# A mixture-of-experts layer that computes only the two experts chosen for each batch, instead of all three

## The chip, the core and the metric

The kernel is one program on one core of a Trainium2 chip. The core has five engines that run side by side, each through its own list of instructions in a fixed order: TensorE (PE in the profile, PEld for its weight loads), VectorE (DVE), ScalarE (ACT), GpSimd (POOL) and SyncE (SP, which here only issues DMAs). They meet through semaphores. The metric is the device time of one execution in microseconds, the median of several runs.

## The reference

Eight layers are added to `x` (8 batches of 128 tokens, width 512) one after another, each computed from a layer norm of `x`. Only the fourth, `_L1_ffn_ref`, and its two neighbours matter here. Cut to its core:

```python
def _L1_ffn_ref(h, gate_w, gate_b, w1, b1, w2, b2):       # h = layernorm(x), (8, 128, 512)
    text_strength = mean(|h[:, 38:, :]|, axis=(1, 2)); vision_strength = mean(|h[:, :38, :]|, axis=(1, 2))
    modality_ratio = text_strength / (vision_strength + 1e-08)          # one number per batch
    gate_scores = softmax(concat([h, modality_ratio]) @ gate_w + gate_b)   # 3 experts per token
    top_val, top_idx = top_k(gate_scores, 2); top_val = top_val / (sum(top_val) + 1e-08)
    pre = einsum('bsd,edf->ebsf', h, w1) + b1             # 3 experts, 512 x 512 each
    act = stack([tanh(pre[0]), gelu(pre[1]), silu(pre[2])])
    expert_out = einsum('ebsf,efd->ebsd', act, w2) + b2
    for i in range(2):
        j = top_idx[:, 0, i]                              # the choice of token 0 serves the whole batch
        moe_out = moe_out + top_val[..., i:i + 1] * expert_out[j, batch_idx]
    return moe_out
```

The experts that a batch uses are those of its first token, so of the three experts' outputs of a batch one is never used. The weights `top_val` are each token's own. Before it stands a grouped attention with rotary positions (32 heads, 8 groups of 4), after it an attention by autocorrelation.

## The kernel before

**Layout.** `x` stays on the chip as `x[128 tokens, batch, 512]`. A product in high precision is made by `split_product` (L38 to L46): both operands are split into a high part of type fp32r and a low rest, and three matmuls high x high, high x low, low x high accumulate (in the trace these are the lines L44, L45, L46). A product of plain f32 operands is one matmul instruction, which the trace shows as two records.

**Grouped attention** (`grouped_attention`, L884) runs over 8 groups `g` and in each over 8 steps `b`, one per batch. In a step PE makes the scores (L1080), projects queries for a later step, transposes the probabilities (L150), multiplies them with the values (L1118) and makes the output product of the step before (`output`, L44 to L46 on `a_wo`, `a_oT`). ACT does the exponentials (L1162), copies `a_probT` (L1174) and the high part `a_oT` (L1179); DVE masks, reduces, normalises, adds to `x` (L1241), and takes the row statistics of the next layer norm (L121, L122). In the last group there is nothing left to project, and the mixture's first steps are placed in steps 4 to 7: normalised rows (`normalise`, L144) are turned by PE (`turn_row`), copied by ACT (`copy_row`, L1417), their low part taken by DVE (`x_low`), sums of absolute values taken by ACT (`row_norm`, L1424), and weight matrices split by ACT (`high_part`, L1433) and POOL (`low_chunks`).

**The mixture** (`mixture_of_experts`, L1457, with class `Mixture`) computes all three experts for all tokens. Its step is `n` = 2 x expert + half of the tokens, six in all. `first_product` makes 4 chunks of 4 x 3 matmuls of 512 columns, `activations` (L1553, L1558) applies the expert's function with its bias and takes the high part, `act_lows` the low part on DVE, `second_product` makes 4 rows of 4 x 3 matmuls, and `add` on DVE adds the bias `b2` (L1660) and the output (L1663), each times a weight per token that is zero for the expert not chosen. PE runs one first product ahead of the second one. The gate, a split product of 4 rows (24 matmuls on `f_gw`), and about 35 small DVE operations, run at the start. The order on every engine is written out by hand; nothing is scheduled.

**After it** `autocorrelation` begins, in another block of the program.

## Time and profile before

| | |
|---|---|
| runs | 1267.77 us median of 3 (1265.22 to 1268.68) |
| profiled execution | 1267.1 us; its span in the trace 1265.3 us |
| PE busy | 1169.9 us, 92% of the span |
| DVE busy | 894.7 us, 71% |
| ACT busy | 417.3 us, 33% |
| POOL busy | 491.3 us, 39% |
| mean granted TensorE clock | 0.978 |
| last group of attention, steps 4 to 7 | about 815 to 859 us |
| mixture | about 859 to 1000 us, then the next block |

How to read it: all times of the trace count from the start of the span. The busy share of PE is an average over stages; what a change of one stage is worth has to be read in that stage, from what PE waits for there. A matmul's own duration includes its latency, and matmuls overlap; what one costs in a row of many is the distance between two starts.

### The profile page before, as it was taken

Reading aid. Unit: us, or ns where it says so; the run is one execution under the profiler, and the core shown is the slowest. Engines: PE = TensorE matmul, PEld = TensorE weight load, DVE = VectorE, ACT = ScalarE, POOL = GpSimd, SP = SyncE. Lnnn points to the kernel's source line nnn. Section 1 sums busy time; section 2 is a strip of 40 time slices with the busy share of each in tenths; the row PEclk is TensorE's granted clock in tenths of the full one; section 3 lists DMA queues with packets and bytes.
Section 4 is the critical chain, followed back from the end, with each engine's and each line's share of the span. In section 5 each row is a group of like instructions: output and inputs, shape, how many; then the busy total and the mean of one; then the engine's idle time right before and its main releaser. Section 6 shows DMA issues by size and latency. Waiting matters only on the chain. (4 is left out here: it accounts for less than half of the span.)

```text
span 1265.3 us, 17399 instructions
## 1 busy us (share of the span) xinstructions
PE 1169.9 (92%) x5816; PEld 843.8 (67%) x5816; DVE 894.7 (71%) x1561; ACT 417.3 (33%) x1122; POOL 491.3 (39%) x463
## 2 busy tenths in 40 slices
PE   5999888899999999999999999979999889998886
PEld 4876635677877777777778777756788555544543
DVE  5588556777777767677767777765653678848996
ACT  4341202222322233223223222354332144411554
POOL 3282624644344444444344334223120213364552
PEclk9999989999999999999999999999999999998998
DMA  6001501101101010011101100203010210000001
GB/s 243 1 1 56 204 0 34 50 26 30 37 27 34 25 41 25 25 33 31 36 25 33 33 25 14 100 1 130 35 67 1 88 41 1 1 0 1 1 2 67
DMA packets 23769, 51.34 MB, mean 41 GB/s; under 512 B 4321, under 2 KB 5346, under 8 KB 22306
## 3 DMA queue, kind: packets, MB, share of 16 engines
q1 hardware_dynamic: 23714, 50.63, 12.1%
q8 instruction: 32, 0.52, 0.2%
q14 instruction: 23, 0.19, 0.0%
HBM read 48.52 MB, written 2.10 MB: 40 GB/s over the span
## 5 line engine op out<-in xcount | busy, mean ns | idle before, releaser
L978 POOL TENSOR_TENSOR a_qT<-a_turned 128x512 f32<-128x512 f32 x64 | 81.4, 1272 | 271.0 <-DVE a_turned L1233 271.0
L1162 ACT ACTIVATE a_prob<-ps,a_bias 128x128 f32<-128x128 f32 x256 | 90.5, 366 | 173.5 <-DVE a_bias L1265 173.5
L44 PE MATMUL ps<-a_xT,a_wq 128*128 128x512 f32 x320 | 138.2, 432 | 4.5 <-issue 4.3
L46 PE MATMUL ps<-a_xT,a_wq 128*128 128x512 f32 x320 | 127.2, 397 | 0.0
L45 PE MATMUL ps<-a_xT,a_wq 128*128 128x512 f32 x320 | 126.9, 397 | 0.0
L1258 DVE COPY_PREDICATED ps<-a_mask,a_fill 128x512 f32<-128x512 int32 x64 | 72.1, 1127 | 67.9 <-issue 66.1
L44 PE MATMUL ps<-a_wo,a_oT 128*128 (+1 forms) x256 | 112.0, 438 | 2.8 <-issue 1.5
L127 POOL TENSOR_SCALAR varpe<-meanvar 128x1 f32<-128x1 f32 x64 | 30.8, 481 | 187.2 <-DVE meanvar L122 187.2
L46 PE MATMUL ps<-a_wo,a_oT 128*128 (+1 forms) x256 | 101.4, 396 | 0.0
L45 PE MATMUL ps<-a_wo,a_oT 128*128 (+1 forms) x256 | 100.3, 392 | 0.0
L1080 PEld LDWEIGHTS ps<-a_kT,a_qT 128*128 128x128 f32 x512 | 66.2, 193 | 41.9 <-issue 38.9
L1080 PE MATMUL ps<-a_kT,a_qT 128*128 128x128 f32 x512 | 69.5, 280 | 7.0 <-POOL a_qT L978 6.8
L44 PEld LDWEIGHTS ps<-a_xT,a_wq 128*128 128x128 f32 x320 | 61.3, 192 | 20.0 <-issue 8.5
L1179 ACT CAST a_oT<-ps 128x512 fp32r<-128x512 f32 x64 | 37.4, 585 | 105.2 <-PE ps L1118 105.2
L1241 DVE TENSOR_TENSOR x<-x,ps 128x512 f32<-128x512 f32 x64 | 44.0, 688 | 38.9 <-PE ps L46 38.8
L45 PEld LDWEIGHTS ps<-a_xT,a_wq 128*128 128x128 f32 x320 | 61.2, 191 | 14.5 <-issue 3.8
L1054 PEld LDWEIGHTS ps<-a_wv,ctxT 128*128 128x128 f32 x512 | 67.0, 191 | 5.4
L46 PEld LDWEIGHTS ps<-a_xT,a_wq 128*128 128x128 f32 x320 | 61.1, 191 | 13.6
L1174 ACT COPY a_probT<-ps 128x512 f32<-128x512 f32 x64 | 37.6, 587 | 95.3 <-PE ps L150 95.3
L1054 PE MATMUL ps<-a_wv,ctxT 128*128 (+1 forms) x512 | 67.4, 275 | 0.0
L1231 DVE TENSOR_TENSOR a_turned<-ps,a_tables 128x512 f32<-128x512 f32 x80 | 54.7, 684 | 16.5 <-PE ps L1044 15.0
L1118 PE MATMUL ps<-a_probT,a_v 128*128 128x512 f32 x128 | 65.4, 592 | 0.7 <-ACT a_probT L1174 0.7
(327 smaller groups left out, 2767.2 us busy)
## 6 DMA issues: line engine op xcount, KB each, us to landing
a_piece<-in_a_wq SPq DMA_DIRECT2D x32, 256.0 KB, 2.6
a_piece<-in_a_wo SPq DMA_DIRECT2D x32, 256.0 KB, 3.0
ctxT<-in_ctxT SPq DMA_DIRECT2D x5, 1024.0 KB, 7.6
ctxT<-in_f_w SPq DMA_DIRECT2D x4, 1024.0 KB, 7.5
x<-in_x SPq DMA_DIRECT2D x8, 256.0 KB, 8.5
f_w<-in_f_w SPq DMA_DIRECT2D x2, 1024.0 KB, 6.9
a_wk<-in_a_wk SPq DMA_DIRECT2D x8, 256.0 KB, 2.6
a_wv<-in_a_wv SPq DMA_DIRECT2D x1, 2048.0 KB, 9.9
```

Of the source, the lines that this page charges most:

```text
L44: nc.tensor.matmul(out, weights[HI], moving[HI], start=first, stop=False)
L45: nc.tensor.matmul(out, weights[HI], moving[LO], start=False, stop=False)
L46: return nc.tensor.matmul(out, weights[LO], moving[HI], start=False, stop=last)
L978: nc.gpsimd.tensor_tensor(dst, turned[:, slot, 0, :], turned[:, slot, 1, :], ALU.add)\
L1054: last = nc.tensor.matmul(ps[:, V_BANK, 0:HD], k.ctxT[:, c, b * P:(b + 1) * P], wv[:, g, c, :], start=c == 0, stop=c == C - 1)
L1080: last = nc.tensor.matmul(bank[:, h * P:(h + 1) * P], qT[:, h, b * P:(b + 1) * P], kT[:, b * P:(b + 1) * P], start=True, stop=True)
L1118: nc.tensor.matmul(ps[:, OT_BANK, :], v[:, b, :], probT[:, b % 2, :], start=True, stop=True)\
L1162: nc.scalar.activation(prob[:, slot, h, :], bank[:, h * P:(h + 1) * P], ACT.Exp, bias=bias[:, slot, h:h + 1], scale=scale, accum_out=total ...
L1174: nc.scalar.copy(probT[:, slot, :], ps[:, PT_BANK, :]).then_inc(S["pt_copied"], 1)
L1231: nc.vector.tensor_tensor(turned[:, slot, 0, :], bank, cos[:, tok], ALU.mult)
L1241: nc.vector.tensor_tensor(k.x[:, b, :], k.x[:, b, :], ps[:, Y_BANK + b % 2, :], ALU.add)\
L1258: nc.vector.copy_predicated(scores, hidden[:, b, :].unsqueeze(1).to_broadcast([P, R, P]), fill[:, :].unsqueeze(1).to_broadcast([P, R, P])) ...
```

## The change

- The mixture now works in 16 units `u`, one for each batch and each of the batch's two chosen experts: `unit(u)` gives the batch `u // 8 * 4 + u % 4` and the slot. Slot 1 is "expert 2 or, where that is not chosen, expert 0", slot 0 is "expert 1 or expert 0". Units 0 to 3 are slot 1 of batches 0 to 3, units 4 to 7 slot 0 of them, units 8 to 15 the same for batches 4 to 7.
- The first product is made of plain f32 operands, 16 matmuls of 128 columns per unit; the expert's `w1` is first copied (ACT, 128 x 2048) from the three loaded ones, with an address from a register, into one of two buffers `f1_w1_of` (unit 1 into a spare one). `x_low` is gone.
- The second product is a split product of 12 matmuls of 512 columns per unit that read `w2` at an address from a register (all three `w2` stay loaded and split, 12 chunks by POOL; before it split six matrices).
- Between them a unit goes DVE `bias`, ACT `activate` (Tanh with scale 1 or 0 for "is expert 0", and Gelu or Silu with scale 1 or 0 for "is the other"), DVE `mix` (sum of the two), ACT `act_high`, DVE `act_low`. DVE then finishes unit u-2 (`add_out`, and row statistics if it is the batch's second unit).
- The gate is made in two halves of four batches. The logits are f32 matmuls of 4 columns, 4 per row, 32 in all. The first half is computed inside step 6 of attention's last group (`front`, `ranks`, `masks` on DVE, `means` and `first_rows` on PE), its choices are read into registers by ACT in step 6 and by PE after first product 2; the second half runs in units 0 to 6. A read of eight values is one instruction (`TENSOR_LOAD`) per engine and half.
- First products 0 and 1 are made in step 7 and just behind it, where before chunks 0 and 1 of the first product stood.
- Loads: `w1` and `b2` go into the place of attention's key and value weights once the last rotation is done, `w2` first into `ctxT`.

The core of the diff:

```diff
@@ grouped_attention, PE, last group
+            if not project and b == 6:
+                for row in range(4):
+                    m.logits(pe, row)
             for row in turned_rows:
                 ...
                 m.turn_row(pe, row)
+            if not project and b == 6:
+                m.means(pe, 0)
+                m.first_rows(pe, 0)
             if not project and b == NB - 1:
-                pe.wait_ge(S["v_copied"], G * NB)
-                m.first_product(pe, 0, [0])
+                m.first_product(pe, 0)
...
-        m.first_product(pe, 0, [1])
+        m.logits(pe, 4)
+        m.logits(pe, 5)
+        m.first_product(pe, 1)
         output(G - 1, NB - 1, range(R))
@@ grouped_attention, ACT, step of the last group
             if not project and b in TURNED_IN:
                 ...
+            if not project and b in (5, 6):
+                m.high_part(act, b - 5)
+            if not project and b == NB - 1:
+                m.copy_first(act, 1, m.expert[m.unit(1)])
             act.wait_ge(S["pt_ready"], t + 1)
             ...
-            if not project and b in (5, 6):
-                m.high_part(act, b - 5)
+            if not project and b == 6:
+                m.row_norm(act, 4)
+                m.expert = m.read_picked(nc.scalar, 0)
+                m.copy_first(act, 0, m.expert[m.unit(0)])
+            if not project and b == NB - 1:
+                m.high_part(act, 2)
+                m.gate_exp(act, 0)
+                m.row_norm(act, 5)
@@ class Mixture
+    def copy_first(self, act, u, expert):
+        ...
+            act.wait_ge(S["pre_ready"], u - 1)
+        ...
+        self.k.nc.scalar.copy(self.w1_buffer(u), self.w1[:, expert, :, :]).then_inc(S["w1_copied"], 1)
+    def first_product(self, pe, u):
+        ...
+            pe.wait_ge(S["mixed"], u - 2)
+        pe.wait_ge(k.xt_copied, NB * 3 + max(b, 3) + 1)
+        pe.wait_ge(S["w1_copied"], u + 1)
+        ...
+    def second_product(self, pe, u, expert):
+        ...
+        pe.wait_ge(S["act_low"], u + 1)
+        for f in range(C):
+            last = split_product(k.nc, k.ps[:, self.OUT_BANKS[u % 3], :], [self.act_T[:, u % 2, part, f, :] for part in (HI, LO)],
+                                 [self.w2[:, expert, part, f, :] for part in (HI, LO)], f == 0, f == C - 1)
+    def activate(self, act, u):
+        ...
+        sc.activation(self.k.ps[:, self.PRE_BANKS[u % 3], :], z, ACT.Tanh, scale=self.low[:, b, s:s + 1])\
+          .then_inc(self.S["acted"], 1)
+        sc.activation(z, z, self.LATER[s], scale=self.pick[:, b, s:s + 1]).then_inc(self.S["acted"], 1)
@@ mixture_of_experts, PE
+        m.turn_row(pe, 6)
+        m.first_product(pe, 2)
+        expert = m.read_picked(nc.tensor, 0)
+        for u in range(NU):
+            m.second_product(pe, u, expert[m.unit(u)])
+            if u == 0:
+                m.turn_row(pe, 7)
+            if u + 3 < NU:
+                m.first_product(pe, u + 3)
+            if u == 0:
+                m.logits(pe, 6)
+                m.logits(pe, 7)
+                m.means(pe, 1)
+            if u == 1:
+                m.first_rows(pe, 1)
+            if u == 6:
+                expert.update(m.read_picked(nc.tensor, 1))
@@ mixture_of_experts, ACT
+        for u in range(NU):
+            m.activate(act, u)
+            if u == 0:
+                m.copy_row(act, 6)
+            m.act_high(act, u)
+            if u == 6:
+                expert.update(m.read_picked(nc.scalar, 1))
+            if u + 2 < NU:
+                m.copy_first(act, u + 2, expert[m.unit(u + 2)])
+            if u == 0:
+                m.row_norm(act, 6)
+                m.copy_row(act, 7)
+                m.row_norm(act, 7)
+            if u == 4:
+                m.gate_exp(act, 1)
@@ mixture_of_experts, DVE
+        for u in range(NU):
+            m.bias(dve, u)
+            if u in biased:
+                m.add_b2(dve, link, biased[u], (0, 1))
+            m.mix(dve, u)
+            if u in biased:
+                m.add_b2(dve, link, biased[u], (2,))
+            m.act_low(dve, u)
+            if u == 0:
+                m.normalise(dve, 7)
+                m.weights(dve, link, 0)
+            if u == 3:
+                m.front(dve, link, 1)
+            if u == 5:
+                m.ranks(dve, link, 1)
+                m.masks(dve, link, 1)
+            if u == 6:
+                m.weights(dve, link, 1)
+            if u >= 2:
+                m.finish(dve, link, u - 2)
```

`biased` holds the units 1 to 4 and 8 to 11.

What this does to the order of ACT's instructions in the last two steps of attention (a_prob: exponentials, a_probT and a_oT: the two copies PE waits for; f_norms: the row norms; cast to a_wq, a_wo or f_w: a high part of a weight matrix). Before, steps 6 and 7:

```order
L1162 ACTIVATE a_prob,a_total<-ps,a_bias 128x128 x4
L1417 CAST a_xT<-ps 128x4x128
L1174 COPY a_probT<-ps 128x512
L1424 ACTIVATE a_wv,f_norms<-xn 128x512
L1179 CAST a_oT<-ps 128x512
L1433 CAST a_wo<-ctxT 128x2048
L1162 ACTIVATE a_prob,a_total<-ps,a_bias 128x128 x4
L1417 CAST a_xT<-ps 128x4x128
L1174 COPY a_probT<-ps 128x512
L1424 ACTIVATE a_wk,f_norms<-xn 128x512
L1179 CAST a_oT<-ps 128x512
```

And now, from behind the row copy of step 6 to step 7's copy of a_probT:

```order
L1457 CAST f_w<-ctxT 128x2048
L1203 COPY a_probT<-ps 128x512
L1206 CAST a_oT<-ps 128x512
L1487 ACTIVATE f_dump,f_norms<-xn 128x512
L1525 TENSOR_LOAD f_chosen
L1633 ISA
L1633 COPY f_w_of<-f_w 128x2048
L1185 ACTIVATE a_prob,a_total<-ps,a_bias 128x128 x4
L1480 COPY f_xT<-ps 128x2x2x128
L1633 ISA
L1633 COPY a_tables<-f_w 128x2048
L1203 COPY a_probT<-ps 128x512
```

The register read and the first weight copy now stand ahead of step 7's exponentials, a second weight copy ahead of its a_probT, and step 6's high part ahead of its a_probT.

The start of the mixture on ACT. Before (f_act is the high part of an activation):

```order
L1424 ACTIVATE a_wv,f_norms<-xn 128x512
L1553 ACTIVATE a_turned<-ps,f_b 128x512
L1558 CAST f_act<-a_turned 128x512
L1553 ACTIVATE a_turned<-ps,f_b 128x512
L1558 CAST f_act<-a_turned 128x512
```

Now, unit 0 and the beginning of unit 1 (f_z is the unit's activation, f_w_of the copied weights):

```order
L1685 ACTIVATE ps<-f_z,f_low 128x512
L1687 ACT_TABLE_LOAD
L1687 ACTIVATE f_z<-f_z,f_pick 128x512
L1480 COPY f_xT<-ps 128x2x2x128
L1697 CAST f_act<-f_z 128x512
L1633 ISA
L1633 COPY f_w_of<-f_w 128x2048
L1487 ACTIVATE f_dump,f_norms<-xn 128x512
L1480 COPY f_xT<-ps 128x2x2x128
L1487 ACTIVATE f_dump,f_norms<-xn 128x512
L1685 ACTIVATE ps<-f_z,f_low 128x512
```

Every unit now has two functions and a copy of 2048 columns, and the weights of first product 2 come behind the whole of unit 0. Table loads stand in units 0, 4, 8 and 12, and two around the second gate's exponential, behind unit 4 and in unit 5 (before: two in the whole mixture).

## Rows read from the trace of the kernel before

**Rows 1.** Stretches: span; busy of PE, PEld, DVE, ACT, POOL; clock; DMA share, GB/s

```profile
859.20:878.50 19.30, 16.17 (x80) 10.21 (x78) 9.51 (x18) 7.87 (x13) 5.99 (x5) 1.00 0.40 151
878.50:998.70 120.20, 118.56 (x519) 96.76 (x517) 72.53 (x112) 34.41 (x46) 24.77 (x17) 1.00 0.10 37
```

**Rows 2.** PE in order of time: start, duration, line, count of records; f32 products of 128 columns

```profile
763.28 1.05 PE L1054 MATMUL ps<-a_wv,ctxT 128*128 x8
764.09 0.47 PE L44 MATMUL ps<-a_wo,a_oT 128*128 x1
...
1034.16 0.39 PE L1782 MATMUL ps<-a_tables,a_prod 128*128 128x128 f32 x2
1034.39 0.39 PE L1783 MATMUL ps<-a_tables,a_prod 128*128 128x128 f32 x2
```

**Rows 3.** PE in order of time: f32 products of fewer columns (four of 68)

```profile
143.34 1.01 PE L675 MATMUL ps<-f_ag,f_xT 128*128 128x68 f32 x8
144.19 3.65 PE L685 MATMUL ps<-f_w,f_xT 128*128 128x512 f32 x8
```

**Rows 4.** PE in order of time: steps 6 and 7 of attention's last group, mixture's last matmul

```profile
837.63 0.66 PE L150 MATMUL ps<-ident,xn 128*128 128x128 f32 x4 [2.24 <-DVE xn L144]
...
842.03 1.02 PE L1118 MATMUL ps<-a_probT,a_v 128*128 128x512 f32 x2
...
852.86 1.02 PE L1118 MATMUL ps<-a_probT,a_v 128*128 128x512 f32 x2
...
859.21 0.60 PE L150 MATMUL ps<-ident,xn 128*128 128x128 f32 x4
...
998.24 0.39 PE L46 MATMUL ps<-a_wo,f_act 128*128 128x512 f32 x1
```

**Rows 5.** The stretch after that wait, PE alone: span, busy, granted clock, DMA

```profile
838.00:841.00 3.00, 2.66 (x11) 0.59 0.00 0
```

**Rows 6.** ACT in order of time: start, duration, line

```profile
832.82 1.90 ACT L1433 CAST a_wq<-ctxT 128x2048 fp32r<-128x2048 f32 x1
...
851.67 0.59 ACT L1174 COPY a_probT<-ps 128x512 f32<-128x512 f32 x1 [2.61 <-PE ps L150]
...
855.02 0.68 ACT L1553 ACTIVATE a_turned<-ps,f_b 128x512 f32<-128x512 f32 x1
855.73 0.62 ACT L1558 CAST f_act<-a_turned 128x512 fp32r<-128x512 f32 x1
...
903.71 0.62 ACT L1558 CAST f_act<-a_turned 128x512 fp32r<-128x512 f32 x1
...
1009.88 0.58 ACT L1853 COPY a_corr<-ps 128x512 f32<-128x512 f32 x1 [4.07 <-PE ps L1783]
1010.54 1.28 ACT L1859 ACT_TABLE_LOAD   x1
1011.84 1.28 ACT L1859 ACTIVATE a_exp<-a_corr,a_negmax 128x128 f32<-128x128 f32 x4
```

**Rows 7.** DVE in order of time: start, duration, line

```profile
884.40 0.17 DVE L1629 TENSOR_TENSOR f_one<-f_one,f_prob 128x8 f32<-128x8 f32 x1
884.61 0.17 DVE L1630 TENSOR_TENSOR f_one<-f_one 128x8 f32<-128x8 f32 x1
...
904.43 0.69 DVE L56 TENSOR_TENSOR f_act<-a_turned,f_act 128x512 fp32r<-128x512 f32 x1 [2.63 <-ACT f_act L1558]
...
979.51 0.75 DVE L1663 SCALAR_TENSOR_TENSOR x<-ps,f_weight,x 128x512 f32<-128x512 f32 x1
980.30 0.69 DVE L121 BATCH_NORM_STATS2 stats<-x 128x6 f32<-128x512 f32 x1
981.03 0.18 DVE L122 BATCH_NORM_AGGREGATE meanvar<-stats 128x2 f32<-128x6 f32 x1
...
1000.25 0.18 DVE L122 BATCH_NORM_AGGREGATE meanvar<-stats 128x2 f32<-128x6 f32 x1
```

**Rows 8.** DMA issues: tile, count, KB, us to landing; a small load

```profile
f_row<-in_f_row SPq DMA_DIRECT2D x1, 64.0 KB, 1.8
```

More of the change, by code:

```diff
@@ L1272, in step @@
                     m.normalise(dve, row)
+            if early and b == 6:
+                m.front(dve, last, 0)
+            if early and b == NB - 1:
+                m.masks(dve, last, 0)
             if before(g, b) and not early:
@@ L1282, in step @@
                 turn(next_g, half, h)
-            if last and b in TURNED_IN:
-                for row in TURNED_IN[b]:
-                    m.x_low(dve, row)
+            if early and b == 6:
+                m.ranks(dve, last, 0)
             if before(g, b):
@@ L1360, in __init__ @@
-        self.whole_loaded = [k.sem(f"f1_whole{n}_loaded") for n in range(self.SLOTS)]
+        self.one = k.sb(ctx, "f1_one", [P, 10, NG])
+        self.pair = k.sb(ctx, "f1_pair", [P, 2, NG])
+        self.row = k.sb(ctx, "f1_row", [P, NG, NE])
+        self.more = k.sb(ctx, "f1_more", [P, NG, NE])
+        self.rank = k.sb(ctx, "f1_rank", [P, NB, NE])
+        self.weight = k.sb(ctx, "f1_weight", [P, NB, NE])
+        self.second = k.sb(ctx, "f1_second", [P, NG, NE])
+        self.low = k.sb(ctx, "f1_low", [P, NB, 2])
@@ L1362, in load_small, with late_tiles, unit @@
+        self.whole_loaded = [k.sem(f"f1_whole{n}_loaded") for n in range(2)]
+    def late_tiles(self):
+        k = self.k
+        with ExitStack() as over:
+            self.act_T = k.sb(over, "f1_act", [P, 2, 2, C, P], F32R)
+            self.z = k.sb(over, "f1_z", [P, 2, D])
+            self.w1_of = k.sb(over, "f1_w1_of", [P, 2, C, D])
+    @staticmethod
+    def unit(u):
+        return u // 8 * 4 + u % 4, 1 - u // 4 % 2
     def load_small(self, sp):
         k = self.k
-        k.load(sp, "f1_gw", self.gw_whole[:, :, :], self.dram["f1_gw"])
@@ new lines, in logits, with means @@
+    def logits(self, pe, b):
+        k = self.k
+        if b == 0:
+            k.arrived(pe, "f1_gw")
+        if b == 4:
+            pe.wait_ge(self.S["picked"], 1)
+        pe.wait_ge(k.xt_copied, NB * 3 + max(b, 3) + 1)
+        for c in range(C):
+            k.nc.tensor.matmul(k.ps[:, self.GATE_BANK, 4 * (b % 4):4 * (b % 4) + 4],
+                               self.xT[:, c // 2, 0, c % 2, b * P:(b + 1) * P], self.gw[:, c, :], start=c == 0, stop=c == C - 1)
+    def means(self, pe, q):
+        k = self.k
+        if q == 0:
+            pe.wait_ge(self.S["constants_ready"], 1)
+        pe.wait_ge(self.S["norm_ready"], 4 * (q + 1))
+        for n, at in enumerate((self.TEXT, self.VISION)):
+            last = k.nc.tensor.matmul(k.ps[:, self.GATE_BANK, at], self.shares[:, n, :], self.norms[:, 4 * q:4 * q + 4],
+                                      start=True, stop=True)
+        last.then_inc(self.S["gate_ready"], 1)
@@ new lines, in first_rows, with read_picked @@
+    def first_rows(self, pe, q):
+        k = self.k
+        pe.wait_ge(self.S["asked"], 2 * q + 1)
+        k.nc.tensor.matmul(k.ps[:, self.GATE_BANK, self.ROW0], self.row0[:, :],
+                           self.logit[:, 4 * q:4 * q + 4, :].rearrange("p b e -> p (b e)"), start=True, stop=True)\
+            .then_inc(self.S["row_ready"], 1)
+    def read_picked(self, eng, q):
+        which = {self.k.nc.tensor: mybir.EngineType.PE, self.k.nc.scalar: mybir.EngineType.Activation}[eng]
+        eng.wait_ge(self.S["picked"], q + 1)
+        rows = range(4 * q, 4 * q + 4)
+        _, values = self.k.nc.values_load_multi_w_load_instructions(
+            self.chosen[0:1, 4 * q:4 * q + 4, :].rearrange("p b s -> p (b s)"), [which], min_val=0, max_val=2,
+            skip_runtime_bounds_check_because="a comparison's 0 or 1 times 1 or 2")
+        return dict(zip([(b, s) for b in rows for s in range(2)], values))
@@ L1575, in _ @@
[L1575 to L1585 removed]
+        expert = m.expert
@@ L2549, in program @@
         upper.close()
-        mixture_of_experts(k, middle, dram, m, table, ahead)
+        mixture_of_experts(k, dram, m, table, ahead)
         middle.close()
```

541 lines of the change are left out of this document (260 added, 281 removed).

## The prediction

> **What bounds the kernel now.** I read the busy shares first: PE is busy for 92% of the span, no other engine beyond 71%. Then the stretches of the mixture [rows 1]: from 878.5 to 998.7 us PE is busy for 118.56 of 120.2 us with 519 matmuls, one every 0.232 us, at full granted clock, while DVE works 72.5 and ACT 34.4 us. The stage is PE's alone; DVE, ACT and POOL are hidden behind it, their table loads and their collisions too. Last I read PE in order of time, from attention's step 6 to the mixture's last matmul, which starts at 998.24 and ends at 998.6 [rows 4]; DVE's last statistics end 1.8 us later [rows 7] and the next block begins. The reader is to see that time can be won here only by fewer PE instructions, and that every wait that the change puts in front of PE counts in full.
>
> **Prices.** A first product is now 16 f32 matmuls of 128 columns. Four such (eight records) lie between 763.28 and 764.09 [rows 2], so one costs 0.2025 and sixteen 3.24 us; another line of the same shape stands 0.23 apart [rows 2], which gives 3.7. I take 3.24, since those rows come from a dense stretch of the same kind, and keep the other as a bound. A second product is 12 x 0.232 [rows 1] + 0.09 for the first behind an f32 one = 2.87. A unit is 6.11 us of PE, sixteen are 97.8. Logits have 4 columns, but four products of 68 columns still take 0.85 us [rows 3], the pace of 128 columns, so weights are what is paid for: 0.21 each as the upper end, half of that as the lower; I take 0.21. A weight copy of 2048 columns on ACT is 1.9, a function on 512 columns is 0.7, two of them 1.3 (the second starts before the first has drained, as far as it does not wait), a cast 0.62, a table load 1.3 from its start to the next function's [rows 6]. DVE pays 0.73 for a 512-column operation with its gap, 0.79 with three operands, 0.9 for the two statistics, 0.21 for one of the small gate operations; an ACT result reaches DVE 0.1 later [rows 6, 7]. No row shows a register read. It lies between nothing and the 1.8 us in which a small DMA lands [rows 8]; I take 1.3, nearer to the fetch, because it is one. The registers in the addresses of the matmuls I cost at nothing: attention's loop, which has them too, keeps its pace in rows 2. The Trainium skill (DMA: Bandwidth & Descriptors) puts the floor of such a read near 0.6 us, and by it the four reads would make the sum about 2.8 us less; no row here shows one.
>
> **Part 1: the end of attention gets longer.** In step 5 ACT's high part (1.9) now stands before the copy that PE waits for: 829.35 + 1.9 + 0.59 = 831.84, where PE was ready at 831.28. In step 6 PE has made half an output by 835.6; then come 16 logits (3.4), a turned row and the means (0.8): 839.8. DVE answers with six small operations, 841.1, ends `front` at 841.5, and only then divides the probabilities (0.9): 842.4. Transposes and the other half output (1.9) bring the value matmul to 844.3, where it stood at 842.03 [rows 4]: 2.3 later. The wait of 2.24 us on the normalised row, which stood there [rows 4], is covered by the logits. In step 7 ACT first copies (1.6), norms (0.7), reads registers (1.3), copies weights (1.9), and only then does the exponentials (1.45): 851.3. Behind these stand a row copy, the second weight copy and the copy of a_probT (0.6 + 1.9 + 0.6): 854.3, in place of 852.26 [rows 6]. First product 0 fills part of that wait. The value matmul starts at 855.0, not 852.86 [rows 4]. Then 0.9 for itself, eight logits 1.7, first product 1 3.24, the last output 2.8: attention's output ends at 863.6 instead of 859.2 [rows 4], **+4.4**.
>
> **Part 2: two waits at the mixture's start.** First product 2 needs its weights, which ACT copies behind unit 0, which DVE starts behind the last addition to x, which waits for that output. So 863.7 + addition 0.73 + statistics 0.9 + bias 0.73, Tanh 0.7, table load 1.3, Silu 0.7, mix 0.83, high part 0.7, copy 1.9 = 872.1. PE has one turned row to do in these 8.4 us. After such a wait the clock falls: behind the wait of 2.24 us the stretch 838 to 841 was granted 0.59, between its levels of 2.4 and 1.2 GHz [rows 5], which cost about 1.7 us. First product 2 then ends at 877.1, the register read at 878.4, second product 0 at 881.3. Now the second wait: PE turns row 7 only here (881.7), and ACT stands waiting for it with unit 1 behind it: row copy and norm 1.3, both functions 1.3, mix 0.8, high part 0.7, copy 1.9 = 887.7. First product 3 with a clock that has fallen again 4.9, logits and means 2.1, second product 1 2.87: 897.6.
>
> **Part 3: the rest runs at PE's pace, with a small stall.** Left are 12 first products (38.9), 14 second ones (40.2), one small matmul 0.25 and a register read 1.3: 80.7. Against a unit's 6.11 stands the relay DVE bias 0.73, two functions 1.4, mix 0.73, high part 0.7, low part 0.7, addition 0.79 = 5.0 with little more for the b2 additions (three of 0.79, of which 2.1 fit into the two waits for ACT), and 0.8 in the units with statistics. It is shorter than PE's unit, so it runs ahead; but units 3 to 8 also carry the second gate's 36 small operations (7.6) and four table loads (5.2). I followed the weight copies: that for unit 5 is ready at 898.3 and wanted at 903.6, 5.3 ahead; the next four follow after 9.0, 7.4, 9.0 and 7.7, together 33.1, where PE asks for 24.4. PE so stalls 8.7 - 5.3 = 3.4. The last matmul ends at 897.6 + 80.7 + 3.3 = 981.6, not 998.6: **-17.0**. The tail on DVE stays 1.8, the blocks after it do not change, and their tables are loaded earlier than before. POOL's 12 chunks end around 864, so its collisions with DVE leave the mixture. The b2, mask and rank operations cost nothing beyond this as long as PE's 6.11 covers them.
>
> **The sum.** The trace spans 1265.3 and its run took 1267.1; minus 17.0 that is 1250.1, and the median of the runs lay 0.7 above the profiled one: 1251. As a cross-check, the mixture made 576 + 24 split matmuls of 0.232 = 139 us and now makes 97.8 + 6.8 of logits: 34.6 less work, of which the waits (14.0), clock (3.4), stall (3.4) and reads on PE (2.6) take back 23.4; but the mixture before also had 4.7 of idle PE [rows 1], which makes 16 without what attention's end covers.
>
> **The rivals.**
> - *Cheaper start, 1240.* Logits at half price (-3.5), register reads at next to nothing (-4.8), the clock staying up (-3.4): 11 us better. For it: all three prices are upper ends. Against: rows 3 and 5. 0.15.
> - *Loads that drain, 1258.* Each table load stops ACT for longer than its row, because what is before it must have left the engine. The row speaks against it: 0.08 us after a copy's end the load starts, and its function 0.02 after it [rows 6]. If each cost twice its row, 1.3 more, unit 0 would pay it once directly and four loads would make the relay late by 5.2: +6.5. The Trainium skill (ScalarE: Activation LUTs, What ACT_TABLE_LOAD costs) adds 1.38 us of drain to every switch of set, which would be +7; this row does not show it. 0.12.
> - *The relay is the bound, 1269.* If the b2 additions do not fit into the waits, a round is 5.0 + 1.2 + 0.4 = 6.6 on average; 14 rounds make 92.4; with gate operations 7.6, five loads 6.5 and a read 1.3, less the lead of 5.3, it is 102.5 from 897.6, that is 1000.1, 1.5 us behind before. 0.12.
> - *Slower, 1280.* The same relay with dear handoffs. A unit passes between engines six times, at 0.1 or less [rows 6, 7]. With the b2 additions covered a round is 5.0 + 0.16 + 0.4 = 5.56 on average, and 14 x 5.56 + the same 10.1 = 88 us breaks even with before at 101, that is at 0.16 more for each handoff; at 0.3 more it is 113, 12 us worse than before. For it: nothing was ever bound by these handoffs in the mixture. Against: the 0.1. 0.07.
> - *Nothing happens.* That the program does not leave out the third expert is excluded by its order: 16 units of 16 and 12 matmuls. Another cover for the same work that leaves the time as it was: 0.03.
>
> **How the numbers follow.** Forecast 0.51. Its bounds are a first product of 3.7 (+6), handoffs 0.1 dearer (+5), reads from nothing to 1.8 (-5, +2); alone it spans 1244 to 1259. The range for 8 in 10 is 1238 to 1267: it takes in the cheap start, the drain and part of the relay. About 0.3% (3.8 us) is what a measurement of this kernel can tell from no change. Faster than 1264: 0.51 + 0.15 + 0.12 + a third of the relay case 0.04 = 0.82. Within: 0.03 + half of the relay case 0.06 = 0.09. Slower: 0.07 + the rest 0.02 = 0.09.
>
> **What would show it right or wrong.** In the profile after: PE idle for some 8 us, released by ACT's copy to f_w_of, right behind attention's last output, and for some 6 us before first product 3, with a clock near half behind both; f32 matmuls of the first product 0.2 apart; from unit 9 on no idle PE; a value matmul of step 7 about 2 us late; the mixture's end near 983 in place of 1000. The forecast is wrong if PE waits in every unit (then the relay is the bound), if a register read takes over 3 us, or if the stretches after 900 show a clock below 0.95.

## The result

The changed kernel takes **1258.37 us** (median of 5 runs, 1257.17 to 1260.22), the kernel before 1268.59 (median of 5, 1265.22 to 1270.53): ratio 0.9927 with a 95% interval of 0.9912 to 0.9942. The forecast was 1251: the sign and the mechanism of the mixture came true, but 10.2 us were gained where 17.0 were forecast.

From the page of the profiled execution: span, and each engine's busy time, share and instructions:

```profile
span 1258.4 us, 17956 instructions
PE 1152.9 (92%) x5984; PEld 844.6 (67%) x5984; DVE 889.3 (71%) x1603; ACT 445.7 (35%) x1138; POOL 476.0 (38%) x465
```

**A common zero.** Up to the middle of attention's last group both programs are the same, yet the scores of steps 4 and 5 start at 815.36 us in the trace of before and at 818.00 here; over all traces of this case it is 814.49 to 819.63. The granted clock of the first 300 us differs from one execution to the next: 0.97 in the trace that came to those scores first, 0.94 in the two that came last. So places of two traces are compared from those scores on, not from the span's start. In the table, "v5 to v6" is the time between the value matmuls of steps 5 and 6, and the last two columns are the starts of attention's last output matmul and of the mixture's last matmul, counted from the scores.

| trace | run, median us | v5 to v6 | attention's last | mixture's last |
|---|---|---|---|---|
| before | 1268.59 | 10.75 | 43.62 | 182.88 |
| forecast (from its steps) | 1251 | 12.5 | 48.0 | 165.9 |
| changed | 1258.37 | 16.22 | 54.15 | 172.95 |
| e1 early copies | 1247.06 | 16.15 | 54.18 | 162.72 |
| e2 wide logits | 1258.46 | 12.97 | 53.41 | 172.90 |
| e3 POOL later | 1258.73 | 16.07 | 51.87 | 173.13 |
| e4 five reads | 1259.31 | 14.72 | 52.59 | 171.26 |
| e5 e2 and e3 | 1255.43 | 12.98 | 48.40 | 169.80 |
| e6 gate behind bias | 1259.06 | 16.25 | 54.18 | 171.48 |
| e7 warm | 1253.96 | 14.74 | 52.58 | 167.95 |
| e8 all mends | 1238.47 | 14.24 | 49.70 | 155.67 |
| e9 unit 0 first | 1239.24 | 12.99 | 48.39 | 152.30 |
| e10 e8, narrow | 1244.05 | 16.15 | 51.85 | 157.89 |
| e11 e2 once more | 1259.81 (one run) | 14.26 | 52.41 | 171.15 |

The mixture ends 9.9 us earlier than before, which is the gain of the runs. Of the 7 us that are missing, 6 are lost before the mixture begins.

### The profile page after: what moved, and what is told of

It is laid out like the page before. It is cut to its first block and busy times, and to the rows that moved or that the text cites. A ratio compares the mean times of both kernels' runs of the same rounds, so it can differ in the third digit from the quotient of the medians.

```text
span 1258.4 us, 17956 instructions
## 1 busy us (share of the span) xinstructions
PE 1152.9 (92%) x5984; PEld 844.6 (67%) x5984; DVE 889.3 (71%) x1603; ACT 445.7 (35%) x1138; POOL 476.0 (38%) x465
## 5 line engine op out<-in xcount | busy, mean ns | idle before, releaser
L44 PE MATMUL ps<-a_xT,a_wq 128*128 128x512 f32 x288 | 125.2, 435 | 4.3 <-issue 4.3
L127 POOL TENSOR_SCALAR varpe<-meanvar 128x1 f32<-128x1 f32 x64 | 28.2, 440 | 239.6 <-DVE meanvar L122 239.6
L46 PE MATMUL ps<-a_xT,a_wq 128*128 128x512 f32 x288 | 114.6, 398 | 0.0
L45 PE MATMUL ps<-a_xT,a_wq 128*128 128x512 f32 x288 | 113.9, 395 | 0.0
L1651 PE MATMUL ps<-f_xT,f_w_of 128*128 128x128 f32 x480 | 59.8, 286 | 16.1 <-ACT f_w_of L1633 16.1
L1651 PEld LDWEIGHTS ps<-f_xT,f_w_of 128*128 128x128 f32 x480 | 58.9, 202 | 18.3 <-issue 17.3
L44 PEld LDWEIGHTS ps<-a_xT,a_wq 128*128 128x128 f32 x288 | 55.3, 192 | 18.2 <-issue 8.3
L1267 DVE TENSOR_TENSOR a_turned<-ps,a_tables 128x512 f32<-128x512 f32 x80 | 54.7, 684 | 16.2 <-PE ps L1061 14.9
## 6 DMA issues: line engine op xcount, KB each, us to landing
a_wv<-in_a_wv SPq DMA_DIRECT2D x1, 2048.0 KB, 11.3
```

The source lines that it names most:

```text
L44: nc.tensor.matmul(out, weights[HI], moving[HI], start=first, stop=False)
L45: nc.tensor.matmul(out, weights[HI], moving[LO], start=False, stop=False)
L46: return nc.tensor.matmul(out, weights[LO], moving[HI], start=False, stop=last)
L1267: nc.vector.tensor_tensor(turned[:, slot, 0, :], bank, cos[:, tok], ALU.mult)
L1651: last = k.nc.tensor.matmul(k.ps[:, self.PRE_BANKS[u % 3], f * P:(f + 1) * P], self.w1_buffer(u)[:, c, f * P:(f + 1) * P], self.xT[:, c // ...
```

## The profile after

PE in order of time (start, duration, line, operands; idle time before it and its releaser in brackets), from step 6 of attention's last group; these rows answer to [rows 4]:

```profile
838.30 4.55 PE L1500 MATMUL ps<-f_gw,f_xT 128*128 128x4 f32 x32
842.72 1.09 PE L150 MATMUL ps<-ident,xn 128*128 128x128 f32 x4
...
847.03 1.11 PE L150 MATMUL ps<-ident,a_prob 128*128 128x128 f32 x4 [0.62 <-DVE a_prob L1318]
...
850.50 1.28 PE L1140 MATMUL ps<-a_probT,a_v 128*128 128x512 f32 x2
854.65 0.77 PE L44 MATMUL ps<-a_wo,a_oT 128*128 128x512 f32 x1 [2.87 <-issue]
...
863.43 1.02 PE L1140 MATMUL ps<-a_probT,a_v 128*128 128x512 f32 x2
...
872.39 0.60 PE L150 MATMUL ps<-ident,xn 128*128 128x128 f32 x4
880.87 5.85 PE L1651 MATMUL ps<-f_xT,f_w_of 128*128 128x128 f32 x32 [7.89 <-ACT f_w_of L1633]
886.48 0.47 PE L44 MATMUL ps<-f_w,f_act 128*128 x1
...
889.36 0.60 PE L150 MATMUL ps<-ident,xn 128*128 128x128 f32 x4
895.82 5.23 PE L1651 MATMUL ps<-f_xT,f_w_of 128*128 128x128 f32 x32 [5.85 <-ACT f_w_of L1633]
900.88 1.85 PE L1500 MATMUL ps<-f_gw,f_xT 128*128 128x4 f32 x16
```

The reader sees the two announced waits of 7.89 and 5.85 us, both released by ACT's copy of a weight matrix; and the gate's 16 narrow matmuls, which take 4.4 us (838.30 to 842.72), not 3.4. The next view says why: stretches with PE's busy time, granted clock and DMA:

```profile
838.00:841.00 3.00, 3.00 (x27) 0.96 0.26 46
841.00:850.00 9.00, 7.03 (x28) 0.50 0.25 103
854.00:858.00 4.00, 3.35 (x10) 0.57 0.00 0
878.00:885.00 7.00, 4.13 (x19) 0.52 0.29 108
892.00:899.00 7.00, 3.18 (x16) 0.51 0.00 0
```

From the middle of the gate's matmuls to the value matmul of step 6 PE runs at 0.50, that is at 1.2 GHz, for 10.2 us. Before, the clock was low for some 3.4 us there (838.5 to 841.9), of which [rows 5] show the most. Next comes DVE in the same step (the four rows of over 1 us are operations of 4 or 8 elements per partition), and in the second fence POOL:

```profile
846.89 0.16 DVE L1562 COPY f_row<-ps 128x12 f32<-128x12 f32 x1
847.09 1.04 DVE L1563 TENSOR_TENSOR f_more<-f_row 128x8 f32<-128x8 f32 x1
848.16 1.20 DVE L1564 TENSOR_TENSOR f_more<-f_row 128x4 f32<-128x4 f32 x1
849.39 1.20 DVE L1565 TENSOR_TENSOR f_rank<-f_more 128x4 f32<-128x4 f32 x1
850.63 1.19 DVE L1566 SCALAR_TENSOR_TENSOR f_rank<-f_more 128x4 f32<-128x4 f32 x1
851.86 0.17 DVE L1567 TENSOR_TENSOR f_rank<-f_more 128x4 f32<-128x4 f32 x1
...
852.35 0.68 DVE L1277 TENSOR_TENSOR x<-x,ps 128x512 f32<-128x512 f32 x1
```

```profile
846.31 5.50 POOL L56 TENSOR_TENSOR f_w<-ctxT,f_w 128x512 fp32r<-128x512 f32 x4 [6.22 <-ACT f_w L1457]
```

The rank operations take 1.2 us each as long as POOL makes its four low parts (846.31 to 851.81), and 0.17 after. Behind them stand the addition, its statistics and the low part of a_oT, which ends at 854.55; PE's wait of 2.87 us before 854.65, marked as issue, is for it. The same wait took 1.49 us before the change.

The rest of the mixture is PE's: one row for the stretch from first product 4 to the last matmul (columns as in [rows 1]), then PE in order of time with its only two waits in it:

```profile
905.93:991.18 85.25, 82.88 (x555) 74.36 (x553) 56.85 (x116) 50.86 (x54) 5.41 (x14) 1.00 0.00 1
```

```profile
940.06 3.81 PE L1651 MATMUL ps<-f_xT,f_w_of 128*128 128x128 f32 x32 [1.85 <-ACT f_w_of L1633]
947.21 3.81 PE L1651 MATMUL ps<-f_xT,f_w_of 128*128 128x128 f32 x32 [0.52 <-ACT f_w_of L1633]
...
972.80 3.73 PE L1651 MATMUL ps<-f_xT,f_w_of 128*128 128x128 f32 x32
979.18 3.73 PE L1651 MATMUL ps<-f_xT,f_w_of 128*128 128x128 f32 x32
982.67 0.48 PE L44 MATMUL ps<-f_w,f_act 128*128 x1
```

A unit is 6.38 us of PE (979.18 - 972.80), its first product 3.49.

## The experiments

All start from the changed kernel. Two theories are at stake for the missing 7 us. *Attention's end*: the low clock in step 6 and the collision with POOL hold PE back there. *The relay*: the chain through DVE and ACT is the real bound, and whatever PE gains it waits for later.

**e1, early copies.** ACT copies the weights of units 2 and 3 before it starts on unit 0.

```diff
+        m.copy_first(act, 2, expert[m.unit(2)])
+        m.copy_first(act, 3, expert[m.unit(3)])
         for u in range(NU):
...
-            if u + 2 < NU:
+            if 2 <= u and u + 2 < NU:
                 m.copy_first(act, u + 2, expert[m.unit(u + 2)])
```

> ACT copies the first-product weights of units 2 and 3 ahead of unit 0's functions instead of behind units 0 and 1; nothing else moves. Theory A (the two waits at the mixture's start are waits for those copies, and the stage behind them is PE's): first product 2 starts behind attention's last output, near 872.8 instead of 880.9; second product 0 waits only for unit 0's low part, near 879.7 instead of 886.5; first product 3 follows at once and second product 1 starts near 888.5 instead of 903.0. Part of that is paid back as longer stalls around the second gate, because unit 1 gets only some 7 us earlier: 1244 to 1250 us for the run, against 1258.4. Theory B (the relay of the sixteen units sets the end, PE's waits only mirror it): the later waits grow by all of it, 1256 to 1259 us.

1247.06 us, ratio to before 0.9849 (0.9802 to 0.9896). PE's waits:

```profile
869.33 3.74 PE L1651 MATMUL ps<-f_xT,f_w_of 128*128 128x128 f32 x32
876.41 0.50 PE L44 MATMUL ps<-f_w,f_act 128*128 x1 [3.34 <-DVE f_act L56]
...
890.00 3.81 PE L1651 MATMUL ps<-f_xT,f_w_of 128*128 128x128 f32 x32 [1.46 <-ACT f_w_of L1633]
```

The two waits of 13.7 us are gone. A new one of 3.34 us came (second product 0 on unit 0's low part), and smaller ones behind it (1.46, 1.19 and 0.37 us), so that PE waits 7.3 us less in all. First products 2 and 3 now run at full clock, 3.57 us each instead of 5.61 and 5.06, which is another 3.5: about a third of the gain is the clock. The mixture ends 10.2 us earlier. The copies were the wait; unit 0's chain only stood in front of them. The relay as the bound falls: under it the waits behind second product 0 would have grown by all that was won, and they grew by 3.1 us.

**e2, wide logits.** The 16 gate matmuls of step 6 get 128 columns: the 4 of the gate, repeated.

```diff
+            if b < 4:
+                k.nc.tensor.matmul(k.ps[:, self.GATE_BANK, 4 * b:4 * b + P].rearrange("p (r e) -> p r e", e=4),
+                                   self.xT[:, c // 2, 0, c % 2, b * P:(b + 1) * P],
+                                   self.gw[:, c, :].unsqueeze(1).to_broadcast([P, 32, 4]), start=c == 0, stop=c == C - 1)
+                continue
```

> The 16 gate matmuls of step 6 of attention's last group get 128 columns (the 4 columns of the gate repeated 32 times) in place of 4; the same results land in the same place. Theory A (the clock falls in step 6 because of what the narrow matmuls are to the throttle): with 128 columns the granted clock stays at 1.00 from 838 to 851, the 16 matmuls take 3.3 to 3.6 us, the step-6 value matmul starts 3 to 3.6 us earlier and the run takes 1254.5 to 1256 us against 1258.4. Theory B (the clock falls because of the waits just before, whatever the columns): the stretch 840 to 850 is again at 0.5 to 0.7 and the run is within 1 us of 1258.4.

The clock stays up, even behind the gate's matmuls, where PE is busy for little more than half of the time:

```profile
836.00:841.00 5.00, 5.00 (x44) 1.00 0.43 156
841.00:846.00 5.00, 2.83 (x16) 1.00 0.15 57
```

The 16 matmuls take 3.57 us, and the value matmul comes 3.2 us earlier, as theory A said. But the run is unchanged (1258.46), which it did not say, and PE shows where the time went:

```profile
836.73 3.73 PE L1501 MATMUL ps<-f_gw,f_xT 128*128 128x128 f32 x32
840.30 0.60 PE L150 MATMUL ps<-ident,xn 128*128 128x128 f32 x4
...
845.68 1.02 PE L1140 MATMUL ps<-a_probT,a_v 128*128 128x512 f32 x2
851.43 0.77 PE L44 MATMUL ps<-a_wo,a_oT 128*128 128x512 f32 x1 [4.72 <-issue]
```

The wait for a_oT grew from 2.87 to 4.72, since DVE's slow rank operations now end last, and the clock fell in that wait. A mend that uncovers the next limit shows nothing in the run's time until both are mended.

**e3, POOL later.** The second matrix' low parts go behind the row factor of row 6.

```diff
-        m.low_chunks(pool, 4, 8)
         k.row_rstd(pool, link, 3, 5)
         k.row_rstd(pool, link, 3, 6)
+        m.low_chunks(pool, 4, 8)
         m.low_chunks(pool, 8, 12)
```

> POOL makes the low parts of the second w2 matrix behind the row factor of row 6 instead of in step 6 of attention. Theory A (the four small rank operations that took 1.04 to 1.20 us each in step 6 are slowed by POOL's 5.5 us of low parts beside them): they take 0.17 us each, the step from value matmul to the next output shrinks from 4.15 us to about 2.6, attention's end comes 1.5 us earlier. At the mixture's start POOL now works until about 877 beside DVE's addition, statistics and bias, which by the 1.44 us of a masked copy beside POOL (0.70 without) could give back up to 2 us: 1256.5 to 1259 us. Theory B (the rank operations wait for something else, such as their own semaphores): they stay at 1.2 us and nothing changes before 860.

The rank operations on DVE take 0.17 us each, and PE (second fence) waits 1.45 instead of 2.87:

```profile
845.50 0.17 DVE L1563 TENSOR_TENSOR f_more<-f_row 128x8 f32<-128x8 f32 x1
845.71 0.17 DVE L1564 TENSOR_TENSOR f_more<-f_row 128x4 f32<-128x4 f32 x1
```

```profile
851.81 0.47 PE L44 MATMUL ps<-a_wo,a_oT 128*128 128x512 f32 x1 [1.45 <-issue]
```

Attention's end comes 2.3 us earlier, and POOL's later work costs nothing at the mixture's start: the wait before first product 2 is 7.89 us as before the edit. Yet the run (1258.73, eight runs) shows no gain. In the trace first product 3 ran almost wholly at the low clock (6.46 us, not 5.06), and the clock fell once more behind it; from attention's last output to the mixture's last matmul it took 2.5 us longer, which ate the gain. e5 below does the same. Why the clock falls there and not in the changed kernel stays open.

**e4, five reads.**

```diff
+                for _ in range(4):
+                    m.read_picked(nc.scalar, 0)
                 m.expert = m.read_picked(nc.scalar, 0)
...
+        for _ in range(4):
+            m.read_picked(nc.tensor, 0)
         expert = m.read_picked(nc.tensor, 0)
```

> The read of eight registers is made five times instead of once, on ACT in step 6 and on PE behind first product 2. With r the price of one read: on ACT 4 r minus 0.84 us of slack before the exponentials of step 7, on PE the reads can run while the matmuls in its queue are still going. The prediction's r of 1.3: ACT idle 5.6 us longer before its first weight copy, the run 4 to 9 us longer than 1258.4. What the trace of the changed kernel suggests (0.37 us idle on ACT, nothing on PE): ACT idle 1.5 us longer, the run at most 1 us longer.

The read can start only when DVE has written the choices (`f_chosen`). DVE's last operation on them and ACT's first weight copy, with one read (the changed kernel) and with five:

```profile
852.26 0.17 DVE L1571 SCALAR_TENSOR_TENSOR f_chosen<-f_rank,f_code 128x8 int32<-128x8 f32 x1
853.39 1.90 ACT L1633 COPY f_w_of<-f_w 128x2048 f32 x1 [0.37 <-issue]
```

```profile
851.86 0.17 DVE L1573 SCALAR_TENSOR_TENSOR f_chosen<-f_rank,f_code 128x8 int32<-128x8 f32 x1
853.14 1.90 ACT L1635 COPY f_w_of<-f_w 128x2048 f32 x1 [0.66 <-issue]
```

ACT's idle time grows by 0.29 us, not by 5.6 or 1.5. But the idle time is not the price of a read. From the end of DVE's operation to the start of the copy it is 0.96 us with one read and 1.11 with five: four more reads add 0.15 us, 0.04 each. The 0.96 us (read, semaphore and address together) come out within 0.02 in all six traces with one read in which the choices came late, at most 0.7 us before ACT had finished its norm, or behind it. Where they were there 2.7 us or more before that (e3, e5, e8, e9, e10), nothing shows at all, here in e5:

```profile
848.62 0.19 ACT L1487 ACTIVATION_READ_ACCUMULATOR f_dump<-xn 128x1 f32 x1
848.71 1.90 ACT L1638 COPY f_w_of<-f_w 128x2048 f32 x1
```

On PE second product 0 starts 5.52 us behind first product 2 with five reads and 5.61 with one. The run takes 1259.31 us, no difference clear of the noise. So a read delays an engine only if the engine gets there before the value is ready or soon after; the forecast charged 1.3 us for each.

**e5, both mends of step 6** (the diffs of e2 and e3).

> The two edits for step 6 of attention together: 128 columns for its 16 gate matmuls, and POOL's low parts of the second w2 matrix behind row 6. Counted from the scores of steps 4 and 5, attention's last output ended 54.4 us later in the changed kernel, 53.6 with the wide matmuls alone, 52.1 with POOL moved alone; the prediction had 48.3. Theory A (what attention's end took beyond the prediction is these two things, each hiding the other when mended alone): about 49 (48.3 to 50), the run 4 to 5.4 us faster, 1253 to 1254.5 us. Theory B (something else in steps 6 and 7 is next in line): 51 to 52, the run 1256 to 1258.

Attention's last output starts 48.40 us behind the scores; the forecast had 48.0. (The expectation counts to its end, the table to its start.) So the two causes explain what attention's end took beyond the forecast: e3 against the changed kernel 2.3 us, e5 against e3 3.5. The run takes 1255.43 us, just short of theory A's 1253 to 1254.5 (ratio 0.9909, 0.9886 to 0.9933, which overlaps with the changed kernel's interval), so the split rests on the traces. The mixture ends 3.15 us earlier in the trace, not 5.75: first product 3 took 6.5 us and the clock fell again behind it, as in e3.

**e6, gate behind bias.**

```diff
             m.bias(dve, u)
+            if u == 7:
+                m.weights(dve, link, 1)
...
-            if u == 6:
-                m.weights(dve, link, 1)
```

> The 15 small operations that make the second four batches' shares move on DVE from behind unit 6's low part (ahead of unit 7's bias) to behind unit 7's bias; nothing else changes. Theory A (PE's stall of 1.85 us before first product 9 is unit 7's bias standing behind those 3.0 us of small operations): the stall before first product 9 is gone or under 0.4 us, that of 0.5 before first product 10 stays, the run is 1.4 to 1.9 us faster, 1256.5 to 1257. Theory B (the stall is a general lack of the relay, built up by the table loads and b2 additions before it): 1.3 to 1.9 us of stall stay there or reappear one unit later, the run 1258 to 1258.5.

```profile
936.62 3.81 PE L1651 MATMUL ps<-f_xT,f_w_of 128*128 128x128 f32 x32 [0.38 <-ACT f_w_of L1633]
943.75 3.81 PE L1651 MATMUL ps<-f_xT,f_w_of 128*128 128x128 f32 x32 [0.52 <-ACT f_w_of L1633]
```

The stall shrinks from 1.85 to 0.38 us and does not reappear, and the mixture ends 1.47 us earlier in the trace. It was 1.84 to 1.89 in every kernel without this edit, in e1 too, where PE came 10 us earlier: it is local, bias 7 behind 15 small operations, not a lead that runs out. The runs (median 1259.06, 1254.68 to 1260.89) can't resolve 1.5 us and show no gain.

**e7, warm.** 30 and 22 useless matmuls of 512 columns in the two waits. The first 30 (the 22 behind row 7 are like them):

```diff
         m.turn_row(pe, 6)
+        pe.wait_ge(S["w_low"], 1)
+        pe.wait_ge(m.attention["low_ready"], NB + 8 * NB)
+        for _ in range(30):
+            nc.tensor.matmul(k.ps[:, m.OUT_BANKS[0], :], m.w2[:, 0, HI, 0, 0:P], m.w2[:, 0, HI, 1, :], start=True, stop=True)
         m.first_product(pe, 2)
```

> PE gets 30 useless matmuls of 512 columns behind row 6 (7.0 us at 0.232) and 22 behind row 7 (5.1 us), into banks that the next products overwrite: work in the two waits for the weight copies, none of it needed. Theory A (the low clock behind the waits comes from PE's idleness, and costs 2.1 us in first product 2 and 1.5 in first product 3): both take 3.5 to 3.7 us as in the steady part, the waits for ACT shrink to 0.9 and 0.8 us, the run is 3 to 4 us faster, 1254.5 to 1255.5. Theory B (the clock falls anyway, or the work itself is slow there): first product 2 stays above 5 us, and the run is at 1258.4 or above.

```profile
870.79 7.09 PE L1758 MATMUL ps<-f_w 128*128 128x512 f32 x30
878.93 3.81 PE L1651 MATMUL ps<-f_xT,f_w_of 128*128 128x128 f32 x32 [1.05 <-ACT f_w_of L1633]
...
891.84 3.81 PE L1651 MATMUL ps<-f_xT,f_w_of 128*128 128x128 f32 x32 [0.85 <-ACT f_w_of L1633]
```

Both first products run at full clock (3.6 us), and the run takes 1253.96 us (0.9892, 0.9873 to 0.991): work that nobody needs makes the kernel 4.4 us faster. In the trace the mixture ends 5.0 us earlier. Of these 3.4 are the two products; the other 1.6 stood before the edit's place already, at attention's end, as in e4's trace.

**e8, all mends**: e1, e2, e3 and e6, row 7 normalised behind unit 0's bias and turned before second product 0, and the first half's shares behind unit 1's bias. What is new in it:

```diff
         m.first_product(pe, 2)
+        m.turn_row(pe, 7)
...
             m.bias(dve, u)
+            if u == 0:
+                m.normalise(dve, 7)
+            if u == 1:
+                m.weights(dve, link, 0)
```

> All mends together: the early weight copies of units 2 and 3, wide gate matmuls, POOL's second matrix behind row 6, the shares of both halves behind a bias, and row 7 normalised behind unit 0's bias and turned ahead of second product 0. If the causes are the ones named and add: 1247.1 for the early copies, minus 4 to 5 for step 6, minus 1.9 for the gate, minus 1 to 2 for row 7: 1238 to 1241 us. If a relay behind them takes the gain (the waits before first products 4 and 10 grow by as much as PE comes earlier): 1243 to 1247.

**1238.47 us**, ratio to before 0.9768 (0.975 to 0.9786): faster than both kernels, and in the range that was forecast for the sum. That range took step 6 at 4 to 5 us and row 7 at 1 to 2. Measured singly, e1, e5 and e6 end the mixture 10.2, 3.15 and 1.5 us earlier, 14.9 together; e8 ends it 17.3 earlier. The other 2.4 us were not taken apart: row 7 had no run of its own, and the late fall of the clock that took back part of e5's gain does not come in e8.

**e9, unit 0 first.** The core of the edit to e8:

```diff
         m.normalise(dve, NB - 2)
+        m.bias(dve, 0)
+        m.mix(dve, 0)
+        m.act_low(dve, 0)
         add(G - 1, NB - 1, stats)
@@ mixture_of_experts, ACT
+        m.activate(act, 0)
         m.copy_first(act, 2, expert[m.unit(2)])
+        m.act_high(act, 0)
         m.copy_first(act, 3, expert[m.unit(3)])
```

> On top of the combination of all mends: unit 0's bias, sum and low part stand on DVE ahead of the last addition of attention (and ACT's two functions and high part of unit 0 ahead of and between the copies for units 2 and 3), since first product 0 is ready long before; row 7 is normalised behind unit 1's bias. In the combination PE still waited 1.61 and 1.24 us there and ran first product and second product 0 partly at the low clock. Theory A (these waits are unit 0's chain behind the last addition): both waits are under 0.5 us, no low clock there, second product 0 starts 4.3 us behind attention's last output instead of 7.9; the run takes 1235 to 1237 us against 1238.5. Theory B (the relay behind has no slack left for PE's coming earlier): the waits before first products 7 to 10, now 0.41, 0.42 and 0.52, grow, and the run stays at 1238 to 1240.

```profile
871.97 0.66 PE L150 MATMUL ps<-ident,xn 128*128 128x128 f32 x4 [1.49 <-DVE xn L144]
```

The wait on unit 0's chain is gone (0.39 us is left before second product 0, marked as issue, where PE's register read stands), and the clock is 1.00 from step 6 to the end of first product 3, as theory A said. But row 7 is now normalised 1.49 us too late, and second product 0 starts 7.25 us behind attention's last output, not 4.3. The later waits do not grow (0.39, 0.40 and 0.51), so theory B is not it either. The trace ends the mixture 3.4 us earlier than e8's, of which 1.3 are attention's end; the runs do not show it (1239.24, 1236.43 to 1241.86; ratio 0.9794, 0.9775 to 0.9813). Whether it is worth anything stays open.

**e10 and e11: are the narrow matmuls to blame for the clock?** e10 is e8 with 4 columns again, e11 the kernel of e2 once more.

> The combination of all mends, but with the 16 gate matmuls of step 6 back at 4 columns. From value matmul of step 5 to that of step 6 the six traces with 4 columns took 14.7 to 16.25 us, the three with 128 columns 13.0 to 14.2. Theory A (narrow matmuls bring the fall of the clock forward into step 6): again 14.7 to 16.3 us, the run 1 to 3 us above 1238.5. Theory B (the difference between the two groups is chance, the fall comes from the waits around): 13.0 to 14.3 us, the run within 1 us of 1238.5.

> The kernel with 128 columns in place of 4 in the 16 gate matmuls of step 6, once more, for its trace alone. Theory A (the columns matter): 13.0 to 14.3 us from value matmul to value matmul as in its first trace (13.0), no fall of the clock before the 16 matmuls are through. Theory B (chance): the clock falls among them as in the traces with 4 columns, 14.7 us or more.

e10: 16.15 us from value matmul to value matmul, and 1244.05 us (ratio 0.9832, 0.9817 to 0.9847), 5.6 above e8 where 1 to 3 were expected. In the traces its mixture ends 2.2 us later than e8's. The other 3.4 us of the medians are not explained; e8 was timed on another chip, and e9, timed together with e10, lies 4.8 below it, with 5.6 in the traces. e11: 14.26 us; the clock was 1.00 until 847 us, some four behind the end of the gate's matmuls. In all: seven traces with 4 columns 14.7 to 16.25 us, the clock falling among the gate's matmuls or within a microsecond of their end, each time for 7 to 10 us; five with 128 columns 13.0 to 14.3, the clock not falling in two of them (e5, e9) and falling 3 to 9 us behind the gate's matmuls in the others, for 3 to 7 us. The columns matter; the waits that follow can bring a fall too. Eight of the narrow matmuls in a row, in step 7, brought no fall in any of the twelve traces. What it is in a narrow matmul that lets the clock fall, no run shows.

## Why the prediction was right in kind and wrong in size

- **What bounds the mixture, the prices: right.** PE's, with two entry waits. From attention's end to the end of second product 1 the forecast had 34.0 us, and it took 33.5 (872.39 to 905.93). The first wait with its turned row is 8.48 us (forecast 8.5), the second, from 889.36 to 895.82, is 6.46 (6.4), and first products 2 and 3 at the fallen clock take 5.6 and 5.1 (5.0 and 4.9). A part of that closeness is two errors that cancel: the products took 0.8 more, and the register read of 1.3 did not show.
- **Part 1, step 5: right.** Value matmul 16.28 behind the scores, forecast 16.5.
- **Part 1, step 6: the step that failed.** "The wait of 2.24 us on the normalised row, which stood there [rows 4], is covered by the logits": it was, and the forecast took the clock to stay up with it, without a word or a term for the case that it falls. It fell while PE was busy with narrow matmuls, and stayed low to the value matmul: the logits took 4.4 us for 3.4, row and means 1.8 for 0.8, transposes and half an output 3.5 for 1.9. That is 3.6 us; e5 against e3 gives 3.5.
- **Part 1, step 7: a term left out.** The rank operations stand ahead of the addition on DVE, beside POOL's low parts. The prediction took small operations at 0.21 us from a stretch without POOL [rows 7] and mentioned collisions only as something that leaves the mixture. By e3 this is worth 2.3 us at attention's end. The Trainium skill (SBUF — State Buffer, Who interferes with whom) has the rule: a DVE instruction with two inputs in SBUF contends with a GpSimd instruction that reads SBUF, and one of them waits out the other. The trace agrees: four POOL instructions, four DVE ones of 1.2 us, while the copy from PSUM among them took 0.16.
- **Register reads: forecast 1.3 us each.** In the changed kernel they cost PE nothing visible, and ACT 0.37 us of idle time, since the 0.96 us from DVE's result to the copy ran mostly behind ACT's other work, and a further read in a row adds 0.04 (e4). The error was to charge as work of the engine what is a delay behind another engine's result. The floor near 0.6 us that the prediction quotes from the Trainium skill (DMA: Bandwidth & Descriptors) is not contradicted as a delay by the 0.96, but it is no price of each read. The read that PE does not pay gave back 1.3 us in the steady part.
- **First product: 3.49 us, not 3.24**, between the two ends given (3.24 and 3.7): 12 times 0.25 is 3.0 us more. It is the largest error of the steady part, and the missing read and the smaller stall hid more than half of it.
- **Stall: 2.4 us, forecast 3.4**, but by another mechanism than the lead that is used up (e6). Steady part in sum: 85.25 us against 84.0.
- **The signs.** The clock of the steady part is 1.00 and PE does not wait in every unit, as said; "from unit 9 on no idle PE" is off by two waits, before first products 9 and 10. Step 7's value matmul was to be some 2 us late and is 7.9 late (45.43 us behind the scores, before 37.50), the clearest sign of where the forecast broke.
- **The sum.** Against the forecast the trace has 6.2 us more at attention's end, 0.5 less at the entry and 1.3 more behind it: 7.0. The measured time lies in the stated range of 1238 to 1267, but the range was made of other things (a dearer first product, dearer handoffs, the rivals), none of which made attention's end late: that it held is partly luck.
- **The rivals.** *Cheaper start* had the reads right, but the logits' price (0.21 us each at full clock, as forecast) and the clock wrong. *Loads that drain* gives the measured time, but not by its mechanism: the load starts 0.01 us behind the function's end, and the next function 0.02 behind the load. In unit 1, which needs no load, the second function starts 0.61 us behind the first (891.11 and 891.72), here 2.00: the load costs 1.39 us in all.

```profile
874.83 0.69 ACT L1685 ACTIVATE ps<-f_z,f_low 128x512 f32<-128x512 f32 x1 [7.23 <-DVE f_z L1675]
875.53 1.28 ACT L1687 ACT_TABLE_LOAD   x1
876.83 0.72 ACT L1687 ACTIVATE f_z<-f_z,f_pick 128x512 f32<-128x512 f32 x1
```

  *The relay is the bound* and *Slower*, with its dear handoffs, are excluded by PE's idle time of 2.4 us in 85, and by e1. A time that agrees with a rival is no evidence for it; its own row has to.

## What to carry to other kernels

Where a wait on a copy or a load opens a stage, ask of every instruction ahead of it on its engine whether it has to be there: two copies moved ahead of work they didn't depend on gave as much as the change itself (11.3 and 10.2 us), a third of it because PE's clock no longer fell in the waits. When work is put beside a busy neighbour, price it from a stretch in which that neighbour runs, and price filler for PE by what the granted clock does under it. Price the read of a register as a delay behind the value's producer, not as work. And mend two suspects together before acquitting either: attention's end came 0.7 us earlier with the one (e2), 2.3 with the other (e3) and 5.8 with both (e5).

## What the runs showed of the hardware

- PE's granted clock fell to half while PE was busy with f32 matmuls of 4 columns; with 128 columns the same 16 took 3.57 us, against 3.49 with 4 columns in e4, where the clock held, and it never fell among them (five traces).
- Useless matmuls in the waits of 7.89 and 5.85 us bought back 2.0 and 1.4 us in the products behind them (e7).
- From DVE's last write of eight values to the ACT instruction that uses them through registers it took 0.95 to 0.97 us with one read (six traces), 1.11 with five in a row; nothing showed where the values were ready early.
- DVE operations of 4 elements per partition took 1.2 us each beside POOL's four instructions of 128x512 (5.50 us together), 0.17 without them.
- The same 815 us of program vary by 5 us from one execution to the next (814.49 to 819.63), with the granted clock of the first 300 us (0.97 to 0.94).
